# Expert gates turned once and spread from eight rows, and two small matmul groups cut into four column tiles

## The chip, the cores and the metric

One core of one Trainium2 chip runs the whole kernel. The metric is the time of one execution in device microseconds (us). Engines are named as the profile names them: PE is TensorE (matmuls), PEld its weight loads, DVE is VectorE, ACT is ScalarE, POOL is GpSimd, and SP is the engine that issues the transfers; SPq is SP's own queue of transfer instructions. A transfer (DMA) is carried by up to 16 DMA engines.

## The reference, cut to what matters

```python
x = layernorm(x)                       # x: (16, 512, 128) float32; xn below
# attention: 16 heads of 8, blocks of 64; block 0 sees all keys, the others a window of 3 blocks
# expert layer: each token is cut into 8 heads of 16 values, t = (xn @ Wm + bm).reshape(-1, 16)
w = softmax(t @ expert_emb)            # 16 experts
topw, topi = top_k(w, 2)
eo = gelu(t @ W1[e] + b1[e]) @ W2[e] + b2[e]      # for all 16 experts, hidden size 64
comb = (eo[topi] * topw).sum()
out = x + (attn @ Wo + bo) + (comb @ Wo_ffn + bo_ffn)
```

## The kernel before, in words

The 16 batches of 512 tokens are worked one after the other. A batch has two phases. In the **gelu phase** (`gelu_phase`) PE makes the hidden values of all experts (`hidden`, L923), ACT takes them through Gelu (L555), PE multiplies them by the second weights (`second`, L935), and DVE multiplies the result by the gates in place, in the tile `gated` (`gate_half`, L719). Beside it run the score chunks for the row maxima (L903, L687), the projections of the next batch, its routing logits (`logits`, L869), and the end of the batch before: turning the attention output (`turn_o`, `turn_back`) and the output projection (`project_out`, L1008 and L1009). In the **softmax phase** (`softmax_phase`) PE makes shifted scores (`shifted`, L959), ACT their exponentials (L540), PE adds up the expert outputs over the experts (`combine`, L945) and attends (`attend`, L975). DVE meanwhile works out the gates of the next batch (`route_first`, `route_second`, `route_gates`, L643 to L660), and at the end of the phase PE turns them (`turn_gates`, L878) and DVE copies them out of PSUM (`take_gates`, L668).

The gates come out of the routing as 512 tokens in four blocks of 128 partitions, and for each head and expert one value. The experts' outputs have 128 rows for half of one head: 8 experts by 16 output values. So a gate is needed once in each of 16 rows. The kernel gets there in two steps: `route_gates` writes each gate twice (`gate_two`, 1024 columns), eight transposes turn them into two banks (`s_bank` and `c_bank`), and two copies bring them to `gates`, 128 rows by two halves. There the rows of half a head are 16 rows (8 experts, each twice). `spread_gates` then issues 16 transfers on SP, one for each half of a head, and each writes the 128 rows of `gated[:, n, :]` from 16 rows of `gates`, each read 8 times.

All transfers of the kernel are issued by SP, in program order. In a batch these are: 16 gate transfers (L340); the store of the last output (L364); the load of x (L300); the row maxima of the first four head groups (`place_max(0)`, 6 transfers, L329); the restack of t (L306, 6); the maxima of the other four groups (`place_max(1)`, L329, 6); zeros (L312, 2); the restack of q (L315, 6) and of k (L321, 6); the load of the residual y (L347). Each group waits on SP for what it reads. The softmax phase's first `shifted` waits for `place_max(0)` to land (`m_in[0]`), its fifth for `place_max(1)`, the gelu phase's first score chunk for the restacks of q and k, and `gate_half(2k)` for gate transfers 2k and 2k+1. `uses` gives the order in which the four PSUM banks are claimed and freed.

Of the kernel before, what the change touches and what calls it, by code (L numbers as in the profile page):

```python
# [53 lines left out]
def key_range(i):  # L54

    if i == 0:
# [33 lines left out]

S, C, U, G = range(4)
PLACE = {"o0": U, "o1": G, "values": U, "back": G, "out": U, "xn": G, "t": U, "q": G, "k": U, "max0": G,
         "logits": G, "max1": S, "att0": U, "att1": G, "comb": C, "gates0": S, "gates1": C}


def place(use):
# [23 lines left out]

def uses_of_softmax(more):
    order = ["max1"] + [("sec", n) for n in range(PAIRS - LAG, PAIRS)] + ["comb", "att0"]
    return order + (["gates0", "gates1"] if more else [])


USES_FIRST = ["xn", "t", "logits", "q", "k", "gates0", "gates1"]
USES_LAST = ["att1", "o0", "o1", "back", "out"]


# [46 lines left out]
def program(nc, x, first, weights, rows, biases, w1b1, minus_d, zeros_d, out):  # L176
    with ExitStack() as ctx:
        def sb(name, shape, dt=F32):
            return ctx.enter_context(nc.sbuf_tensor(name, shape, dt))
# [46 lines left out]
        rt = [P, NT * FH * NE]  # L226
        z, z2 = (sb(n, rt) for n in ("z", "z2"))

        gate_two = sb("gate_two", [P, NT * 2 * P])
        pz, c1 = (gate_two[:, k * N:(k + 1) * N] for k in range(2))  # L230

        gates = sb("gates", [P, 2, N])
        one1, one2 = gates[:, 0, :], gates[:, 1, :]
        top = sb("top", [P, 8, NT * FH])

        t_st = [sb(f"t_st{p}", [FFN_ROWS + 3, FH, N], BF16) for p in range(2)]
# [58 lines left out]
        def _(sp):  # L295
# [35 lines left out]

            def spread_gates():

                sp.wait_ge(s_free, uses.full("gates0"))
                for n in range(2 * FH):
                    h, u = HEAD_ORDER[n // 2], n % 2
                    if n == 0:
                        sp.wait_ge(c_free, uses.full("gates1"))
                    r = 32 * (h % 4) + 16 * u
                    sp.dma_start(gated[:, n, :],  # L340
                                 gates[r:r + 16, h // 4, :].unsqueeze(1).broadcast_to([16, 8, N])).then_inc(
                                     gates_in[n // 2], 16)

            def load_y(b):
# [238 lines left out]
        def _(dve):  # L583
# [37 lines left out]
            def by_expert(t):  # L621
                return t[:, :].rearrange("p (r e) -> p r e", r=R)

            def per_head(k, spread=True):
                v = top[:, k, :]
                return v.unsqueeze(2).broadcast_to([P, R, NE]) if spread else v
# [24 lines left out]
            def route_gates():  # L651
                link(nc.vector.tensor_tensor(by_expert(c1), by_expert(one2), ranks, ALU.mult))
                keep_first(one2, 1)
                link(nc.vector.tensor_tensor(c1[:, :], one1[:, :], one2[:, :], ALU.add))
                dve.wait_ge(pz_ready, pz_s.up())
                link(nc.vector.tensor_reduce(per_head(4, False), by_expert(pz), AX.X, ALU.add))
                link(nc.vector.reciprocal(top[:, 5, :], top[:, 4, :]))
                link(nc.vector.tensor_tensor(z2[:, :], pz[:, :], c1[:, :], ALU.mult))
                twice = [P, R, NE, 2]
                nc.vector.tensor_tensor(gate_two[:, :].rearrange("p (r e k) -> p r e k", r=R, k=2),  # L660
                                        by_expert(z2).unsqueeze(3).broadcast_to(twice),
                                        per_head(5).unsqueeze(3).broadcast_to(twice),
                                        ALU.mult).then_inc(gate_ready, 1)

            def take_gates():
                for k in range(2):
                    dve.wait_ge(full[k], uses.full(f"gates{k}"))
                    nc.vector.tensor_copy(gates[:, k, :], banks[k][:, :]).then_inc(free[k], 1)  # L668

            def take_v():  # L670
                dve.wait_ge(u_full, uses.full("values"))
# [167 lines left out]
        def _(pe):  # L839
# [25 lines left out]
            def logits():  # L865
                pe.wait_ge(u_free, uses.full("t"))
                claim("logits")
                for j in range(NT):
                    ins = mm(g_bank[:, j * P:(j + 1) * P], t32[:, j * P:(j + 1) * P], emb_sb[:, :], start=True, stop=True)  # L869
                ins.then_inc(g_full, 1)  # L870

            def turn_gates():
                pe.wait_ge(gate_ready, gate_s.up())
                for k in range(2):
                    claim(f"gates{k}")
                    for j in range(NT):
                        at = (2 * j + k) * P
                        ins = nc.tensor.transpose(banks[k][:, j * P:(j + 1) * P], gate_two[:, at:at + P], ident[:, :])  # L878
                    ins.then_inc(full[k], 1)

            def values():

# [119 lines left out]
            def project_out():  # L1002
                pe.wait_ge(c_free, comb_free[0])
                pe.wait_ge(g_free, uses.full("back"))
                claim("out")
                for j in range(NT):
                    tok = slice(j * P, (j + 1) * P)
                    mm(u_bank[:, tok], combT[:, tok], wof_sb[:, :], start=True, stop=False)  # L1008
                    ins = mm(u_bank[:, tok], oT[:, tok], woa_sb[:, :], start=False, stop=True)  # L1009
                ins.then_inc(u_full, 1)  # L1010

            def softmax_phase(p, more):
# [165 lines left out]
```

## Time and profile before

| what | value |
|---|---|
| time of a run, median of 3 | 1109.26 us (1109.21 to 1112.82) |
| the profiled execution, its own time | 1105.66 us |
| its span, first to last instruction | 1103.6 us |
| PE busy | 993.5 us, 90% |
| DVE busy | 870.4 us, 79% |
| ACT busy | 796.4 us, 72% |
| POOL busy | 438.4 us, 40% |
| SP's transfers, share of 16 DMA engines | 54.4% |

Busy shares are averages over both phases. PE's is an upper limit, because matmuls are pipelined and their ends are modelled. Transfers are not an engine's busy time; they show in the queue's share and in the time that SP spends in its issue instructions.

### The profile page before, as it was taken

Reading aid. Unit: us, or ns where it says so; the run is one execution under the profiler, and the core shown is the slowest. Engines: PE = TensorE matmul, PEld = TensorE weight load, DVE = VectorE, ACT = ScalarE, POOL = GpSimd, SP = SyncE. Lnnn points to the kernel's source line nnn. Section 1 sums busy time; section 2 is a strip of 40 time slices with the busy share of each in tenths; the row PEclk is TensorE's granted clock in tenths of the full one; section 3 lists DMA queues with packets and bytes.
Section 4 is the critical chain, followed back from the end, with each engine's and each line's share of the span. In section 5 each row is a group of like instructions: output and inputs, shape, how many; then the busy total and the mean of one; then the engine's idle time right before and its main releaser. Section 6 shows DMA issues by size and latency. Waiting matters only on the chain.

```text
span 1103.6 us, 41270 instructions
## 1 busy us (share of the span) xinstructions
PE 993.5 (90%) x18240; PEld 484.9 (44%) x18240; DVE 870.4 (79%) x1536; ACT 796.4 (72%) x882; POOL 438.4 (40%) x411
## 2 busy tenths in 40 slices
PE   1498999989899898989989899998989989898996
PEld 0134435444453444435444443544445354443534
DVE  8787888777878877887887888777797887788671
ACT  0278687786868768687786868768686876868783
POOL 3543172623517153261724427163251715326121
PEclk9699999999999999999999999999999999999998
DMA  1664827457384655838456482745748465573730
GB/s 59 132 126 101 161 48 165 96 108 148 83 156 68 142 104 106 168 54 169 84 119 127 101 167 46 154 95 108 155 74 160 73 143 103 107 157 55 153 61 21
DMA packets 114171, 122.96 MB, mean 111 GB/s; under 512 B 19053, under 2 KB 80877, under 8 KB 113886
## 3 DMA queue, kind: packets, MB, share of 16 engines
q1 hardware_dynamic: 113994, 120.33, 54.4%
q8 instruction: 144, 2.36, 0.9%
q14 instruction: 33, 0.27, 0.1%
HBM read 10.24 MB, written 4.19 MB: 13 GB/s over the span
## 4 chain that ended last, share of the span: by engine, by line
PE 59%; DVE 29%; ACT 4%; issue 3%; POOL 3%; SPq 0%; DMA 0%; ACTq 0%; DVEq 0%; POOLq 0%
PE ring L923 13%; DVE part_max L687 7%; PE g_bank L935 7%; DVE gated L719 7%; PE u_bank L935 6%; PE chunks L903 6%; PE g_bank L975 4%; PE u_bank L975 4%; ACT arena L540 3%; PE ring L959 3%; PE u_bank L862 3%; POOL gated L461 2%; DVE v_dg L677 2%; DVE xn L612 2%; PE g_bank L869 2%
## 5 line engine op out<-in xcount | busy, mean ns | idle before, releaser
L555 ACT ACTIVATE arena<-ring 128x1024 f32<-128x1024 f32 x512 | 498.0, 1021 | 226.0 <-PE ring L923 225.9
L461 POOL TENSOR_TENSOR gated<-gated 128x512 f32<-128x512 f32 x128 | 174.6, 1364 | 430.7 <-DVE gated L719 428.3
L687 DVE TENSOR_REDUCE part_max<-chunks 128x16 f32<-128x1024 f32 (+1 forms) x256 | 278.7, 1089 | 67.8 <-PE chunks L903 64.8
L923 PE MATMUL ring<-t_st,w_st 99*32 99x512 bf16 x4096 | 276.9, 382 | 0.4 <-ACT arena L555 0.3
L540 ACT ACTIVATE arena<-ring 128x1024 f32<-128x1024 f32 (+1 forms) x256 | 217.2, 926 | 35.3 <-PE ring L959 35.1
L923 PEld LDWEIGHTS ring<-t_st,w_st 99*32 99x32 bf16 x4096 | 113.1, 96 | 188.1 <-issue 98.3
L935 PE MATMUL u_bank<-arena,weights 128*32 128x512 f32 x1024 | 136.6, 601 | 0.0
L935 PE MATMUL g_bank<-arena,weights 128*32 128x512 f32 x1024 | 135.7, 602 | 0.0
L959 PE MATMUL ring<-q_st,k_st 64*64 64x64 bf16 (+2 forms) x4096 | 100.5, 218 | 32.8 <-ACT arena L540 29.5
L719 DVE SCALAR_TENSOR_TENSOR gated<-g_bank,first,gated 128x512 f32<-128x512 f32 x128 | 95.8, 748 | 27.6 <-PE g_bank L935 26.5
L719 DVE SCALAR_TENSOR_TENSOR gated<-u_bank,first,gated 128x512 f32<-128x512 f32 x128 | 95.8, 749 | 25.7 <-PE u_bank L935 23.7
L959 PEld LDWEIGHTS ring<-q_st,k_st 64*64 64x64 bf16 x4096 | 69.4, 108 | 103.9 <-ACT arena L540 71.0
L903 PE MATMUL chunks<-k_st,q_st 64*64 64x192 bf16 (+1 forms) x2560 | 99.5, 248 | 9.0 <-DVE part_max L687 5.3
L903 PEld LDWEIGHTS chunks<-k_st,q_st 64*64 64x64 bf16 x2560 | 47.7, 105 | 118.2 <-issue 91.2
L470 POOL TENSOR_TENSOR y<-y,bo 128x128 f32<-128x128 f32 x64 | 27.2, 457 | 147.7 <-DMA y<-in_x 147.7
L975 PE MATMUL u_bank<-arena,v_dg 128*32 128x64 f32 (+3 forms) x1664 | 65.0, 293 | 0.0
L668 DVE COPY gates<-chunks 128x512 f32<-128x512 f32 x32 | 20.7, 686 | 53.1 <-PE chunks L878 53.1
L975 PE MATMUL g_bank<-arena,v_dg 128*32 128x64 f32 (+3 forms) x1664 | 57.9, 282 | 0.8 <-ACT arena L540 0.8
L975 PEld LDWEIGHTS u_bank<-arena,v_dg 128*32 128x32 f32 x1664 | 38.1, 112 | 21.1 <-issue 8.0
L945 PE MATMUL chunks<-gated,weights 128*32 128x512 f32 x256 | 35.7, 629 | 12.0 <-POOL gated L461 12.0
L975 PEld LDWEIGHTS g_bank<-arena,v_dg 128*32 128x32 f32 x1664 | 37.5, 110 | 15.1 <-issue 2.5
L935 PEld LDWEIGHTS u_bank<-arena,weights 128*32 128x32 f32 x1024 | 24.3, 108 | 30.9 <-issue 26.1
(112 smaller groups left out, 1144.0 us busy)
## 6 DMA issues: line engine op xcount, KB each, us to landing
gated<-gates SPq DMA_DIRECT2D x256, 256.0 KB, 5.5
t_st<-t_parts SPq DMA_DIRECT2D x96, 128.0 KB, 4.5
q_st<-q_parts SPq DMA_DIRECT2D x96, 128.0 KB
k_st<-k_parts SPq DMA_DIRECT2D x96, 128.0 KB, 2.7
xt<-in_x SPq DMA_DIRECT2D x16, 256.0 KB, 4.9
y<-in_x SPq DMA_DIRECT2D x16, 256.0 KB, 3.3
out<-y SPq DMA_DIRECT2D x16, 256.0 KB, 5.6
q_st<-m_parts SPq DMA_DIRECT2D x192, 4.0 KB, 1.7
```

Source lines behind the costliest of these rows:

```text
L461: nc.gpsimd.tensor_tensor(gated[:, 2 * j, :], gated[:, 2 * j, :], gated[:, 2 * j + 1, :], ALU.add).then_inc(halves_added, 1)
L540: nc.scalar.activation(prob_half[g // 4][:, g % 4, at:at + UNIT_WIDTH[n]], src, ACT.Exp).then_inc(prob_ready, 1)
L555: nc.scalar.activation(hid[:, gi % G_RING, :, :], ring[:, gi % 2, :, :], ACT.Gelu).then_inc(hid_ready, 1)
L687: nc.vector.tensor_reduce(part_max[:, g % 4, to:to + 2 * n].rearrange("p (a n) -> p a n", a=2), src, AX.X, ALU.max).then_inc(s_free, 1)
L719: nc.vector.scalar_tensor_tensor(gated[:, n, :], banks[at][:, :], b2col[:, n % 2:n % 2 + 1], gated[:, n, :], ALU.add, ALU.mult).then_inc(f ...
L862: ins = mm(banks[at][cols, :], weight[:, cols], xnT[:, :], start=True, stop=True)
L903: ins = mm((s_bank, c_bank)[crossed][HALF * half:HALF * (half + 1), col:col + width], q_st[p][rows, g, qb * BZ:(qb + 1) * BZ], k_st[p][row ...
L923: ins = mm(ring[32 * q:32 * (q + 1), gi % 2, a, :], w1_st[:, t * P + 32 * q:t * P + 32 * (q + 1)], t_st[p][:, h, :], start=True, stop=True)
L935: ins = mm(banks[at][32 * a:32 * (a + 1), :], w2_sb[:, t, :], hid[:, slot, a % 2, :], start=True, stop=True)
L945: ins = mm(c_bank[32 * q:32 * (q + 1), :], head_sum[:, group, :], gated[:, 8 * group + 2 * q, :], start=(group == 0), stop=(group == 1), s ...
L959: ins = mm(ring[HALF * half:HALF * (half + 1), n, bank, c0:c0 + width], k_st[p][rows, g, m * BZ:(m + 1) * BZ], q_st[p][rows, g, lo:lo + wi ...
L975: ins = mm(banks[at][32 * q:32 * (q + 1), lo:lo + width], v_dg[:, V_ORDER.index(m), 4 * grp + q, :], prob_half[grp][:, q, col + off:col + ...
```

## The change

1. The gates are made once: `route_gates` writes 512 columns into `c1`, `turn_gates` makes four transposes into `s_bank` alone, `take_gates` is one copy, and `gates` has 128 rows by 512. The use of `c_bank` for them is gone.
2. `spread_gates` still issues 16 transfers of 128 rows each, but each now reads 8 rows of `gates`, 16 times each.
3. `logits`: instead of four matmuls with 128 tokens as weights, sixteen with 32 tokens each, which write four groups of 32 partitions.
4. `project_out`: instead of eight matmuls with 128 tokens as weights, thirty-two with 32 tokens each, in the same way.

The tiles keep their places: `pz`, `c1`, `gates`, `one2` take the room of `gate_two` and the old `gates`.

```diff
-         "logits": G, "max1": S, "att0": U, "att1": G, "comb": C, "gates0": S, "gates1": C}
+         "logits": G, "max1": S, "att0": U, "att1": G, "comb": C, "gates": S}
...
             def spread_gates():
-                sp.wait_ge(s_free, uses.full("gates0"))
+                sp.wait_ge(s_free, uses.full("gates"))
                 for n in range(2 * FH):
                     h, u = HEAD_ORDER[n // 2], n % 2
-                    if n == 0:
-                        sp.wait_ge(c_free, uses.full("gates1"))
-                    r = 32 * (h % 4) + 16 * u
+                    r = NE * h + 8 * u
                     sp.dma_start(gated[:, n, :],
-                                 gates[r:r + 16, h // 4, :].unsqueeze(1).broadcast_to([16, 8, N])).then_inc(
+                                 gates[r:r + 8, :].unsqueeze(1).broadcast_to([8, FD, N])).then_inc(
                                      gates_in[n // 2], 16)
...
-                twice = [P, R, NE, 2]
-                nc.vector.tensor_tensor(gate_two[:, :].rearrange("p (r e k) -> p r e k", r=R, k=2),
-                                        by_expert(z2).unsqueeze(3).broadcast_to(twice),
-                                        per_head(5).unsqueeze(3).broadcast_to(twice),
-                                        ALU.mult).then_inc(gate_ready, 1)
+                nc.vector.tensor_tensor(by_expert(c1), by_expert(z2), per_head(5), ALU.mult).then_inc(gate_ready, 1)
 
             def take_gates():
-                for k in range(2):
-                    dve.wait_ge(full[k], uses.full(f"gates{k}"))
-                    nc.vector.tensor_copy(gates[:, k, :], banks[k][:, :]).then_inc(free[k], 1)
+                dve.wait_ge(s_full, uses.full("gates"))
+                nc.vector.tensor_copy(gates[:, :], s_bank[:, :]).then_inc(s_free, 1)
...
                 for j in range(NT):
-                    ins = mm(g_bank[:, j * P:(j + 1) * P], t32[:, j * P:(j + 1) * P], emb_sb[:, :], start=True, stop=True)
+                    for q in range(4):
+                        tok = slice(j * P + 32 * q, j * P + 32 * (q + 1))
+                        ins = mm(g_bank[32 * q:32 * (q + 1), j * P:(j + 1) * P], t32[:, tok], emb_sb[:, :],
+                                 start=True, stop=True)
...
                 pe.wait_ge(gate_ready, gate_s.up())
-                for k in range(2):
-                    claim(f"gates{k}")
-                    for j in range(NT):
-                        at = (2 * j + k) * P
-                        ins = nc.tensor.transpose(banks[k][:, j * P:(j + 1) * P], gate_two[:, at:at + P], ident[:, :])
-                    ins.then_inc(full[k], 1)
+                claim("gates")
+                for j in range(NT):
+                    ins = nc.tensor.transpose(s_bank[:, j * P:(j + 1) * P], c1[:, j * P:(j + 1) * P], ident[:, :])
+                ins.then_inc(s_full, 1)
...
                 for j in range(NT):
-                    tok = slice(j * P, (j + 1) * P)
-                    mm(u_bank[:, tok], combT[:, tok], wof_sb[:, :], start=True, stop=False)
-                    ins = mm(u_bank[:, tok], oT[:, tok], woa_sb[:, :], start=False, stop=True)
+                    for src, weight in ((combT, wof_sb), (oT, woa_sb)):
+                        for q in range(4):
+                            tok = slice(j * P + 32 * q, j * P + 32 * (q + 1))
+                            ins = mm(u_bank[32 * q:32 * (q + 1), j * P:(j + 1) * P], src[:, tok], weight[:, :],
+                                     start=(src is combT), stop=(src is oT), skip_group_check=True)
```

## Rows read from the trace of the kernel before

**Rows 1.** PE at the end of a batch (start us, us, what): turning the gates.

```profile
304.69 1.09 PE L878 MATMUL chunks<-first,gate_two 128*128 128x128 f32 x8
305.71 0.61 PE L923 MATMUL ring<-t_st,w_st 99*32 99x512 bf16 x8
```

**Rows 2.** PE: four transposes, the projection, the logits, each with its successor.

```profile
244.45 0.66 PE L990 MATMUL u_bank<-first,o_sb 128*128 128x128 f32 x4
245.04 1.08 PE L975 MATMUL g_bank<-arena,v_dg 128*32 128x64 f32 x32
...
258.96 0.49 PE L1008 MATMUL u_bank<-weights,combT 128*128 128x128 f32 x2
...
260.94 1.07 PE L935 MATMUL g_bank<-arena,weights 128*32 128x512 f32 x8
261.82 1.05 PE L923 MATMUL ring<-t_st,w_st 99*32 99x512 bf16 x16
...
279.99 1.13 PE L869 MATMUL g_bank<-first,t 128*128 128x128 f32 x8
281.05 1.06 PE L935 MATMUL u_bank<-arena,weights 128*32 128x512 f32 x8
```

**Rows 3.** DVE at the end of a batch; in brackets its idle time before.

```profile
305.38 1.29 DVE L668 COPY gates<-chunks 128x512 f32<-128x512 f32 x2 [3.04 <-PE chunks L878]
...
308.13 1.22 DVE L687 TENSOR_REDUCE part_max<-chunks 128x16 f32<-128x1024 f32 x1 [0.87 <-PE chunks L903]
```

**Rows 4.** SP's queue over one batch: start us, us spent issuing, transfers.

```profile
241.49 24.71 SPq L340 DMA_DIRECT2D gated<-gates  x16
266.25 1.60 SPq L364 DMA_DIRECT2D out<-y  x1
267.90 1.83 SPq L300 DMA_DIRECT2D xt<-in_x  x1
277.30 3.75 SPq L329 DMA_DIRECT2D q_st<-m_parts  x6
281.14 5.31 SPq L306 DMA_DIRECT2D t_st<-t_parts  x6
288.89 4.23 SPq L329 DMA_DIRECT2D q_st<-m_parts  x6
293.17 1.47 SPq L312 DMA_DIRECT2D q_st<-in_zeros  x2
294.68 4.69 SPq L315 DMA_DIRECT2D q_st<-q_parts  x6
299.42 3.86 SPq L321 DMA_DIRECT2D k_st<-k_parts  x6
303.32 1.76 SPq L347 DMA_DIRECT2D y<-in_x  x1
```

**Rows 5.** Packets of 258 to 266 us (spread alone), of 38.7 to 40.0 us (three-row transfers alone).

```profile
DMA packets 798, 1.46 MB, mean 182 GB/s; under 512 B 87, under 2 KB 87, under 8 KB 798
...
DMA packets 24, 0.10 MB, mean 76 GB/s; under 512 B 12, under 2 KB 12, under 8 KB 12
...
q1 hardware_dynamic: 24, 0.10, 19.3%
```

**Rows 6.** Two stretches of the spread: us, five engines busy, PEclk, DMA share, GB/s.

```profile
243.00:245.20 2.20, 1.84 (x40) 0.93 (x36) 2.17 (x9) 1.77 (x2) 1.44 (x4) 1.00 0.90 99
...
258.00:266.00 8.00, 8.00 (x120) 4.36 (x112) 5.60 (x11) 5.15 (x6) 1.27 (x1) 1.00 0.83 182
```

**Rows 7.** PE: the first shifted scores of the fourth and of the last batch.

```profile
287.65 0.80 PE L959 MATMUL ring<-q_st,k_st 64*64 64x128 bf16 x32
...
1070.87 0.79 PE L959 MATMUL ring<-q_st,k_st 64*64 64x128 bf16 x32
```

**Rows 8.** SP's queue, the first batch's spread; the page, median us from issue to landing.

```profile
47.38 22.42 SPq L340 DMA_DIRECT2D gated<-gates  x16
...
q_st<-m_parts SPq DMA_DIRECT2D x192, 4.0 KB, 1.7
```

More of the change, by code:

```diff
@@ L122, in uses_of_softmax @@
     order = ["max1"] + [("sec", n) for n in range(PAIRS - LAG, PAIRS)] + ["comb", "att0"]
-    return order + (["gates0", "gates1"] if more else [])
-USES_FIRST = ["xn", "t", "logits", "q", "k", "gates0", "gates1"]
+    return order + (["gates"] if more else [])
+USES_FIRST = ["xn", "t", "logits", "q", "k", "gates"]
 USES_LAST = ["att1", "o0", "o1", "back", "out"]
@@ L227, in program @@
         z, z2 = (sb(n, rt) for n in ("z", "z2"))
[L229 to L233, printed above, removed]
+        pz, c1, gates, one2 = (sb(n, [P, N]) for n in ("pz", "c1", "gates", "one2"))
+        one1 = gates
         top = sb("top", [P, 8, NT * FH])
```

## The prediction

> **What bounds the kernel now.** I read the page first: PE is busy 90% of the span (table above), so anything taken off PE is worth looking for on the path. Then the chain of work that ended last over one batch: it runs mostly through PE, with short stays on DVE (row maxima, gates) and ACT. Then PE's timeline, to see what each changed group costs from its own start to the start of its successor. There the reader is to see that PE goes from one group into the next with hardly a gap [rows 1, 2], while DVE waits 3.04 us for the turned gates and 0.87 us again for the first score chunk [rows 3].
>
> Last I read SP's queue, because the change touches what SP sends. Per batch, the 16 gate transfers take 24.71 us to issue and all others together 1.60 + 1.83 + 3.75 + 5.31 + 4.23 + 1.47 + 4.69 + 3.86 + 1.76 = 28.50 us [rows 4]. That is 53.2 us of a batch of (1070.87 - 287.65) / 12 = 65.27 us (the fourth and the last are 12 apart) [rows 7]. The other 12 us are three waits for data: 269.73 to 277.30, 286.45 to 288.89, 305.08 to 306.74 [rows 4]. So SP is not the bound now, but it is the nearest one, 12 us behind PE, and its queue is in order: whatever the spread takes longer, the small transfers behind it get later.
>
> **The parts on PE.** Turning the gates takes 305.71 - 304.69 = 1.02 us for eight transposes; four take 245.04 - 244.45 = 0.59 [rows 1, 2]: 0.43 saved. DVE's single copy instead of two and the 512-column product instead of the 1024-column one (some 0.6 us each) come off an engine that waits for PE at this place [rows 3], so they are costed at nothing; without that cover they would be worth 1.2 us a batch. Logits: 281.05 - 279.99 = 1.06 us. No row shows them in four column tiles; the nearest stream of the same length (512 columns, 128 rows deep, float32, four tiles) is L935 with 261.82 - 260.94 = 0.88 [rows 2]: 0.18 saved. Projection: 260.94 - 258.96 = 1.98 us; twice the length in four tiles would be about 2 x 0.87 = 1.74: 0.24 saved. Bounds for the two tiled groups together: nothing, and 0.6. In sum 0.43 + 0.18 + 0.24 = 0.85 us a batch, 12.8 over 15 batches, and about 1 us in prologue and tail: 13.8 us, with the bounds 7 and 17. This is what the change gives if nothing stands in its way.
>
> **The gate transfers.** They are still 16 of 128 rows of 2 KB. What changes is the shape of the source: 8 rows read 16 times, not 16 rows read 8 times. Does this change how many of the 16 DMA engines carry one? The packets answer by a sign that each transfer leaves. From 258 to 266 us only the spread runs: 798 packets, of which 87 are tiny ones (under 512 B) and 711 are data, that is 5.55 transfers of 128; 87 / 5.55 = 16 tiny packets per transfer, one for each of its 16 source rows [rows 5]. From 38.7 to 40.0 us only transfers of three rows of 8 KB run: 12 data packets, four transfers, and 12 tiny ones, three per transfer; and the queue is busy at 19.3%, which is 3 of 16 engines (18.75%) [rows 5]. Those three-row transfers stand in line for three engines while thirteen are idle. So the number of engines follows the number of rows in the slowest dimension, and I take 8 engines for the new spread.
>
> Weighed against the Trainium skill, "DMA: Bandwidth & Descriptors", section "Why a DMA increments its semaphore by 16 and not by 1": the number of engines is the largest number up to 16 that divides the slowest dimension of both sides, and only these engines post a completion. By that rule it would be 8 here, and rows 5 agree with it at 3 and at 16; a source of 8 rows is in no row.
>
> Eight engines have twice the packets each. The spread keeps its engines busy already: DMA share 0.83 at 182 GB/s in its fastest stretch, 0.90 at 99 GB/s just after it has begun [rows 6]. So its pace is the engines', not SP's: SP alone needs 3.75 / 6 = 0.63 us for a transfer [rows 4], and the spread takes T = 24.71 / 16 = 1.54. With half the engines at the same rate each, T = 3.09 us. Bounds: at the fastest stretch's rate without a pause, an engine moves 182 / (16 x 0.83) = 13.7 GB/s, and 262144 B over eight take 2.39 us; at the rate of the first stretch, 99 / (16 x 0.90) = 6.9 GB/s, 4.76 us. I take 3.09, the doubling of a whole spread, because that spread contains both kinds of stretch.
>
> The price by the skill alone: "SBUF — State Buffer", section "Door 1: The DMA port swizzle", gives 27.2 GB/s for a port and puts 16 such rows on four ports, 8 on two. Alone, a new transfer would then take 262144 / 54.4 GB/s = 4.8 us (an estimate from that page). The 99 GB/s of the first stretch fit its 109 for four ports; the 182 later exceed it, since several transfers with other rows are then in flight.
>
> **Where the time goes.** What is late next is `place_max(0)`, behind the spread, the output store and the load of x. It lands at spread start + 16 T + 1.60 + 1.83 + 3.75 + 1.7 [rows 4, 8]; PE needs it 287.65 - 241.49 = 46.2 us after the spread's start [rows 4, 7]. That holds only up to T = 2.33. With T = 3.09 it lands at 58.3, 12 us late. PE stands at L959, and everything queued on PE behind it stands too: `second`, `combine`, `attend`, the next gates. From there SP never catches up within the batch. `place_max(0)` has landed at a time S; SP has run since S - 1.7, and issues t, the second maxima, zeros, q, k and y, 21.3 us in all, so it is free again at S + 19.6, while PE's turned gates are there at S + 18.4 (305.38 and half of 1.29, less 287.65) [rows 3, 7]. The gates do not set the next spread; SP does. A batch therefore lasts 16 T + 28.5 = 77.9 us, against 65.3. The threshold is 16 T + 28.5 = 65.3, T = 2.30.
>
> The sum: the first spread starts at 47.38, and the first batch's softmax phase at 47.38 + 16 T + 1.83 + 3.75 + 1.7 = 54.7 + 16 T = 104.1 [rows 4, 8]. 15 batches of 77.9 make 1168.9. From the last one's softmax phase to the end of the span 1103.6 - 1070.87 = 32.7 [rows 7]. Span 1305.7, against 1103.6. The profiled execution was 2.1 longer than its span, and the median of the runs is 3.6 above that execution: 1311 us. As a formula, 520.6 + 256 T. PE's savings don't show in it, since PE waits anyway.
>
> **The rivals.**
> - *The transfers still use 16 engines*, because 128 rows are written and the engines are given by these. For it: the destination is the same. Against: three-row transfers never spread further. Then all of the 13.8 us are left: 1109.3 - 13.8 = 1095.5 us.
> - *Eight engines, but a lighter load for each*: with half the engines reading at once they hinder one another less. It decides at T = 2.30: below that the longer spread lies in SP's 12 us of waits and the result is 1095 to 1100. It would take more than the fastest stretch's rate without any pause (2.39), so it gets little.
> - *Eight engines in step*, all the time at the first stretch's rate: T = 4.76, 520.6 + 1218.6 = 1739 us. For it: the first 2.2 us of a spread. Against: now, that passes.
> - *The column tiles gain nothing or cost*: at most some 6 us in either direction, and nothing where SP is the bound.
>
> **How the numbers follow.** Chances: forecast with T between 2.42 and 3.86 80%; T above that 5%, T from 2.33 to 2.42 1%; transfers still on 16 engines 11%; T below 2.28 2%, and a tie between 1%. The range is the formula at 2.42 and 3.86, 1140 to 1510 us, a little wider than the pace bounds below and short of the in-step case above. No change within 0.5% (some 5.5 us, about what a measurement of this kernel can tell) needs T within 0.05 us of the threshold. Slower 86%, same 1%, faster 13%.
>
> **What would show it.** Right: the issue row of the spread grows from 24.7 to about 49 us; tiny packets are 8 per transfer; DMA share during the spread is about 0.45; PE's wait for the maxima of `m_parts` before L959, now absent in mid-kernel, is some 10 us a batch; SP has no idle time. In it, the turned gates take 0.59 us on PE, logits about 0.88, projection about 1.74. Wrong: the spread's issue row stays near 25 us (first rival), or is below 37 (second).

## The result, and the profile after

The kernel became slower. Four runs of each:

| what | before | after |
|---|---|---|
| median (lowest to highest), us | 1111.04 (1109.21 to 1114.34) | 1272.90 (1271.45 to 1278.33) |
| ratio after to before, 95% interval | | 1.146 (1.141 to 1.151) |
| profiled execution / its span, us | 1105.66 / 1103.6 | 1271.45 / 1269.3 |
| PE busy, us | 993.5 (90%) | 1015.4 (80%) |
| mean granted clock of PE | 0.982 | 0.925 |

A time given for a kernel is the median of all its executions; a ratio is estimated with those left out that took over 1.5% more than the fastest of the same kernel, and so is not the quotient of two medians.

The chain of work that ended last shows at once what kind of change this is. Before it ran through PE and DVE:

```profile
PE 59%; DVE 29%; ACT 4%; issue 3%; POOL 3%; SPq 0%; DMA 0%; ACTq 0%; DVEq 0%; POOLq 0%
```

The same part of the page of the changed kernel:

```profile
SPq 52%; PE 19%; DVE 12%; DMA 8%; issue 3%; ACT 3%; POOL 2%; ACTq 0%; DVEq 0%; POOLq 0%
```

SP's queue went from nothing to half of the path. This is its queue over one batch (the fourth), with the same columns as [rows 4] (start us, us spent issuing, transfers):

```profile
273.14 42.60 SPq L335 DMA_DIRECT2D gated<-gates  x16
315.78 3.38 SPq L359 DMA_DIRECT2D out<-y  x1
319.21 3.84 SPq L297 DMA_DIRECT2D xt<-in_x  x1
323.09 4.01 SPq L326 DMA_DIRECT2D q_st<-m_parts  x6
327.20 3.86 SPq L303 DMA_DIRECT2D t_st<-t_parts  x6
331.11 5.11 SPq L326 DMA_DIRECT2D q_st<-m_parts  x6
336.27 1.50 SPq L309 DMA_DIRECT2D q_st<-in_zeros  x2
337.81 4.72 SPq L312 DMA_DIRECT2D q_st<-q_parts  x6
342.57 4.12 SPq L318 DMA_DIRECT2D k_st<-k_parts  x6
346.74 0.59 SPq L342 DMA_DIRECT2D y<-in_x  x1
347.93 45.30 SPq L335 DMA_DIRECT2D gated<-gates  x16
```

The spread takes 42.60 us where it took 24.71 [rows 4], 2.66 us for one of its transfers instead of 1.54. Each row begins within 0.1 us of the end of the one above it, up to the last, which begins 0.6 us later: the three waits of 12 us in [rows 4] are gone. From one spread to the next it is 347.93 - 273.14 = 74.8 us. Over the whole run the spread takes 40.8 to 46.0 us to issue, 44.1 in the mean (2.76 for a transfer), and the distance from spread to spread is 73.0 to 78.2, 75.6 in the mean, against 65.3.

That last gap of 0.6 us is larger in other batches. SP's own list of waits (us in total, times, longest) says what it waits for:

```profile
SPq L335 <- DVE gates L658: 22.7, 11, 3.8
```

In 11 of 15 batches the gates are ready only after SP is free. So SP has some idle time left, and what ends it is the copy of the gates by DVE.

PE meets this at the first shifted scores, as in [rows 7]. PE's timeline in the same batch, with its idle time in brackets:

```profile
320.17 0.39 PE L905 MATMUL chunks<-first,mx 128*32 128x64 f32 x4
328.29 1.06 PE L950 MATMUL ring<-q_st,k_st 64*64 64x128 bf16 x32 [7.74 <-DMA q_st<-m_parts]
329.29 1.93 PE L926 MATMUL g_bank<-arena,weights 128*32 128x512 f32 x8
330.99 1.94 PE L926 MATMUL u_bank<-arena,weights 128*32 128x512 f32 x8
...
335.69 1.07 PE L936 MATMUL chunks<-gated,weights 128*32 128x512 f32 x8
```

Two things stand in it. PE waits 7.74 us for the row maxima of `m_parts`. And after this wait `second` takes 1.93 us, not the 1.07 that the same group takes in [rows 2]. The windows of the wait and of what follows say why (columns as in [rows 6]):

```profile
319.90:328.30 8.40, 0.64 (x9) 0.48 (x9) 1.72 (x5) 2.19 (x2) 1.17 (x1) 0.76 0.38 80
328.30:335.70 7.40, 7.40 (x122) 2.92 (x122) 4.24 (x6) 3.56 (x5) 1.65 (x1) 0.58 0.88 110
335.70:347.00 11.30, 9.50 (x286) 5.66 (x284) 7.52 (x12) 10.53 (x14) 1.65 (x1) 1.00 0.50 133
```

The granted clock is 0.58 for 7.4 us: most of that stretch at the lower of its two levels, 1.2 GHz, until it is back at 2.4 GHz. Before it rose again PE had worked through; before it fell PE had stood idle.

The waits of the changed kernel for this change, from the list of waits (us in total, times, longest):

```profile
PE ring L950 <- DMA q_st<-m_parts: 123.8, 20, 9.6
...
DVE gated L709 <- DMA gated<-gates: 31.9, 28, 3.7
...
PE u_bank L878 <- DVE gated L709: 24.0, 16, 1.9
```

The first makes 123.8 / 16 = 7.7 us a batch. The third follows from the second: the first gate pair of a batch lands too late for `gate_half`, DVE stands, and PE behind it, 24.0 / 16 = 1.5 us a batch.

What a single transfer left behind, from 284 to 314 us, where only the spread runs:

```profile
DMA packets 1533, 3.02 MB, mean 101 GB/s; under 512 B 92, under 2 KB 92, under 8 KB 1528
```

1528 - 92 = 1436 data packets are 11.2 transfers of 128, so each has 92 / 11.2 = 8.2 tiny ones, where [rows 5] had 16. The DMA share in the same 30 us is 0.46:

```profile
284.00:314.00 30.00, 27.85 (x483) 13.19 (x478) 23.21 (x36) 20.36 (x23) 14.03 (x13) 1.00 0.46 101
```

The groups that the change touched on PE, each with its successor (the prediction's three terms): turned gates 347.10 - 346.51 = 0.59 us, logits 313.88 - 313.00 = 0.88.

```profile
313.00 1.08 PE L861 MATMUL g_bank<-first,t 128*32 128x128 f32 x32
313.88 1.07 PE L926 MATMUL u_bank<-arena,weights 128*32 128x512 f32 x8
...
346.51 0.66 PE L869 MATMUL chunks<-first,c 128*128 128x128 f32 x4
347.10 0.62 PE L914 MATMUL ring<-t_st,w_st 99*32 99x512 bf16 x8
```

### The profile page after: what moved, and what is told of

The parts are those of the page before. It is cut to its first block, busy times and chain, and to the rows that moved or that the text cites. A ratio compares the mean times of both kernels' runs of the same rounds, so it can differ in the third digit from the quotient of the medians.

```text
span 1269.3 us, 43412 instructions
## 1 busy us (share of the span) xinstructions
PE 1015.4 (80%) x19328; PEld 487.8 (38%) x19328; DVE 852.5 (67%) x1520; ACT 797.2 (63%) x882; POOL 438.9 (35%) x411
## 4 chain that ended last, share of the span: by engine, by line
SPq 52%; PE 19%; DVE 12%; DMA 8%; issue 3%; ACT 3%; POOL 2%; ACTq 0%; DVEq 0%; POOLq 0%
SPq L335 37%; DMA gated<-gates 7%; SPq L326 6%; DVE gated L709 3%; PE g_bank L926 3%; SPq L297 3%; PE ring L950 3%; PE u_bank L966 3%; ACT arena L535 3%; PE ring L914 2%; SPq L359 2%; DMA q_st<-m_parts 2%; PE u_bank L926 1%; PE chunks L936 1%; POOL gated L456 1%
## 5 line engine op out<-in xcount | busy, mean ns | idle before, releaser
L914 PE MATMUL ring<-t_st,w_st 99*32 99x512 bf16 x4096 | 281.1, 385 | 1.0 <-issue 1.0
L950 PE MATMUL ring<-q_st,k_st 64*64 64x64 bf16 (+2 forms) x4096 | 102.9, 229 | 146.9 <-DMA q_st<-m_parts 123.8
L914 PEld LDWEIGHTS ring<-t_st,w_st 99*32 99x32 bf16 x4096 | 116.5, 97 | 189.1 <-issue 99.1
L950 PEld LDWEIGHTS ring<-q_st,k_st 64*64 64x64 bf16 x4096 | 74.0, 116 | 223.4 <-DMA q_st<-m_parts 135.7
L926 PE MATMUL g_bank<-arena,weights 128*32 128x512 f32 x1024 | 151.5, 666 | 0.0
L926 PE MATMUL u_bank<-arena,weights 128*32 128x512 f32 x1024 | 147.1, 639 | 0.0
L465 POOL TENSOR_TENSOR y<-y,bo 128x128 f32<-128x128 f32 x64 | 27.2, 457 | 159.0 <-DMA y<-in_x 159.0
L658 DVE COPY gates<-chunks 128x512 f32<-128x512 f32 x16 | 11.1, 692 | 62.6 <-PE chunks L869 62.6
L926 PEld LDWEIGHTS u_bank<-arena,weights 128*32 128x32 f32 x1024 | 28.2, 117 | 41.2 <-issue 38.2
```

What stands on the lines that cost most here:

```text
L914: ins = mm(ring[32 * q:32 * (q + 1), gi % 2, a, :], w1_st[:, t * P + 32 * q:t * P + 32 * (q + 1)], t_st[p][:, h, :], start=True, stop=True)
L926: ins = mm(banks[at][32 * a:32 * (a + 1), :], w2_sb[:, t, :], hid[:, slot, a % 2, :], start=True, stop=True)
L950: ins = mm(ring[HALF * half:HALF * (half + 1), n, bank, c0:c0 + width], k_st[p][rows, g, m * BZ:(m + 1) * BZ], q_st[p][rows, g, lo:lo + wi ...
```

## The experiments

So far everything fits the prediction's account: eight engines, each as fast as before, hence a spread of twice the length (or nearly). But the account has two halves. That the longer spread in SP's queue makes the batches longer is in the rows above. That the *number of engines* makes the spread slow is only an inference. The twelve runs take this apart. Ratios are against the kernel before in the same series, with 95% intervals.

### Eight engines alone

**shape8**: the kernel before, whose transfers read every second of their 16 rows, 16 times each (gates stand there twice, so the data are the same).

```diff
-                                 gates[r:r + 16, h // 4, :].unsqueeze(1).broadcast_to([16, 8, N])).then_inc(
+                                 gates[r:r + 16:2, h // 4, :].unsqueeze(1).broadcast_to([8, 16, N])).then_inc(
```

> The kernel before with one thing changed: each gate transfer reads every second one of its 16 source rows (the rows are pairs of equal ones), 8 rows read 16 times each. Gates are still made twice, turned with eight transposes, and nothing is tiled. Theory, the number of DMA engines follows the source's 8 rows: 8 tiny packets per transfer, DMA share in the spread near 0.45, 16 transfers issued in 42 to 46 us instead of 24.7, time 1265 to 1285 us, as with the whole change. Rival, the source lies on too few rows' places (8 neighbouring rows instead of 16): here the 8 rows span the same 16 places as before, so the time would be near 1111. In between, issue time of 32 to 40 us: both have a part.

Measured: 1110.72 us, ratio 1.0007 (0.9979 to 1.0034). No loss. The window in mid-spread and the packets of the same stretch, 250 to 264 us:

```profile
250.00:264.00 14.00, 13.40 (x204) 7.03 (x200) 11.94 (x22) 7.96 (x9) 1.43 (x2) 1.00 0.50 158
```

```profile
DMA packets 1128, 2.22 MB, mean 158 GB/s; under 512 B 63, under 2 KB 63, under 8 KB 1125
```

Share 0.50 and 63 tiny packets for 8.3 transfers, 7.6 each: eight engines. But they move 158 GB/s, which is 158 / (16 x 0.50) = 19.8 GB/s each; in the changed kernel it is 101 / (16 x 0.46) = 13.7. The spread took 26.76 us to issue:

```profile
243.04 26.76 SPq L340 DMA_DIRECT2D gated<-gates  x16
```

The spread took 2 us of SP's spare 12 more, and the time did not change. So the forecast had the number of engines right, and its step from half the engines to twice the time wrong.

### Each part alone

**tiles_only**: the kernel before with only the two groups in four column tiles. **once_no_tiles**: the changed kernel without them.

```diff
-                for j in range(NT):
-                    ins = mm(g_bank[:, j * P:(j + 1) * P], t32[:, j * P:(j + 1) * P], emb_sb[:, :], start=True, stop=True)
+                for j in range(NT):
+                    for q in range(4):
...
```

> The kernel before with only the four-tile logits and output projection. By the terms of the prediction: logits 1.06 to 0.88, projection 1.98 to 1.74 us, 0.42 a batch, with prologue and tail 6.3 to 7 us in all: 1111.0 - 6.5 = 1104.5. Rival, the tiles gain nothing on the path because a wait on DVE follows at once: 1111.

Measured: 1096.04 us, ratio 0.9883 (0.9847 to 0.9918): 1.2% less time, and 8 us below what was expected. An undisturbed batch (one with PE's clock granted in full and no wait beyond the usual ones) lasts 64.81 us against 65.24, so 0.43 less; the two tiled terms of the prediction are 0.18 + 0.24 = 0.42. That is 6.5 us over 15 batches. The spans of the two profiled executions differ by 1103.6 - 1094.4 = 9.2; most of the rest goes with PE's clock: before, 3 of the first 14 batches contain a stretch like the one below (not in the changed part) and last 66.75 us instead of 65.24; this kernel has one, and its mean clock is 0.994 instead of 0.982. Why it has fewer is not shown.

```profile
430.00:435.00 5.00, 5.00 (x152) 3.14 (x147) 2.72 (x4) 3.06 (x4) 0.00 (x0) 0.76 0.71 193
```

> The changed kernel without the column tiles (logits and projection as before). Theory, SP's queue sets the length of a batch, so what PE saves is waited away: 1271 to 1276 us, no difference that can be measured from the changed kernel. Rival, PE's 0.4 us a batch count also here: 1279.

Measured: 1268.63 us, ratio 1.1407 (1.1341 to 1.1473), which can't be told from the changed kernel (1.141 to 1.151). The saving on PE is there in tiles_only and is waited away here. The whole loss lies in how the gates are made and spread.

### The placement of the eight rows

What differs between shape8 and the changed kernel is where the eight rows lie: every second row, or side by side.

**near8**: the kernel before, each transfer reading eight rows side by side.

```diff
-                                 gates[r:r + 16, h // 4, :].unsqueeze(1).broadcast_to([16, 8, N])).then_inc(
+                                 gates[r:r + 8, h // 4, :].unsqueeze(1).broadcast_to([8, 16, N])).then_inc(
```

> The kernel before with one thing changed: each gate transfer reads the first 8 of its 16 source rows, 16 times each, so 8 neighbouring rows instead of every second of 16. The gates of four of each eight experts are left out and those of the other four stand in their place, so only its time says something. The number of DMA engines is 8, as in the run that read every second row (1110.7 us). First theory, 8 engines are enough to make the loss: it would be about 1111 like that run, since it has the same 8 engines. New theory, what counts is how many rows lie side by side: each engine's rate falls from about 20 to about 14 GB/s, the spread takes 42 to 46 us to issue, time 1265 to 1280 us, the whole loss of the change.

Measured: 1287.23 us, ratio 1.1556 (1.1498 to 1.1614). One index apart from shape8, and the whole loss is there, even a little more than the 1280 expected at most. Window from 290 to 315 us, in mid-spread (the traced execution took 1295.15 us, the longest of the four):

```profile
290.00:315.00 25.00, 24.64 (x350) 10.83 (x342) 19.27 (x31) 17.79 (x20) 12.89 (x12) 1.00 0.45 89
```

The same eight engines (share 0.45), now at 89 / (16 x 0.45) = 12.4 GB/s each. Transfers that follow each other begin at rows 0, 16, 64, 80 here, and at 0, 8, 32, 40 in the changed kernel. The wider steps between transfers don't help (89 GB/s here, 101 there): what counts are the rows within one.

**spread_by_pool**: the changed kernel, with the 16 transfers issued by GpSimd from its own queue.

```diff
-                    sp.dma_start(gated[:, n, :],
+                    pool.dma_start(gated[:, n, :],
...
```

> The changed kernel, but the 16 gate transfers are issued by GpSimd, two ahead of the residual add and the others spread through the gelu phase; VectorE waits for the last gate transfer before it overwrites the gates. The source stays 8 neighbouring rows. Theory, transfers wait in the DMA engines for the source rows, whoever issues: 1255 to 1310. Rival, the low eight engines are the trouble and GpSimd's transfers use others in turn: 1095 to 1150. GpSimd's time for writing descriptors may delay its own sums and add to either.

Measured: 1278.21 us, ratio 1.1526 (1.1472 to 1.1579). The window in mid-spread:

```profile
275.00:300.00 25.00, 20.03 (x403) 11.48 (x399) 16.73 (x36) 13.41 (x14) 9.93 (x16) 0.91 0.87 100
```

Share 0.87: nearly all 16 engines are busy, from another queue and another issuing engine, and together they move 100 GB/s, as the eight did: twice the engines at half the rate. This run differs in more than the number of engines (its packets are larger, as the last section shows), so by itself it is the weaker witness. With near8 and shape8 it fits from both sides: half the engines on spaced rows lose nothing, and nearly twice the engines on adjacent rows gain nothing.

**rows_apart**: the changed kernel, but with the columns of `c1` in such an order that the eight rows of a transfer lie four apart (DVE writes the product in two instructions).

```diff
-                    r = NE * h + 8 * u
+                    r = 32 * (h // 2) + 2 * (h % 2) + u
...
-                                 gates[r:r + 8, :].unsqueeze(1).broadcast_to([8, FD, N])).then_inc(
+                                 gates[r:r + 29:4, :].unsqueeze(1).broadcast_to([8, FD, N])).then_inc(
```

> The changed kernel with the gates' rows in another order: the 8 rows that one transfer reads lie 4 apart (VectorE's last product writes its columns in that order, in two instructions). Gates still turned once, 8 rows read 16 times, all tiles kept. New theory, the source rows' places set the pace: with rows 4 apart the engines no longer hinder one another, each moves 20 GB/s or more, a transfer takes 1.3 to 1.6 us, SP's waits are back, and what PE saves counts: 0.43 + 0.43 us a batch less than before, 1107.7 - 13.8 = 1094, or 1090 if fewer stretches run at half clock. First theory, 8 engines at a given rate: 1270.

> The kernel rows_apart once more, beside the next one. Batch length without a stretch at half clock 64.38 us, as before; 1095 to 1103 us, ratio 0.990 to 0.994, according to how many stretches run at half clock.

Measured: 1102.63 us, ratio 0.9931 (0.9902 to 0.9960), and in another series 1101.66, 0.9906 (0.9873 to 0.9940). The change with its rows moved takes 0.7% and 0.9% less time than the kernel before, a small gain but outside the intervals; the 1094 us expected were missed by 8. Nor is it shown to be better than the column tiles alone, which had 1096.04 us and 0.9883, though its undisturbed batch is shorter (64.38 us against 64.81, 0.43 for the gates that are turned once). SP spent 17.71 us on this spread; that looks like a pace far above that of before, but it isn't one. SP's row, and the windows of the same spread:

```profile
241.95 17.71 SPq L335 DMA_DIRECT2D gated<-gates  x16
```

```profile
248.00:252.00 4.00, 4.00 (x77) 1.97 (x81) 3.95 (x8) 3.14 (x4) 0.00 (x0) 1.00 0.53 144
...
268.00:272.00 4.00, 4.00 (x60) 1.37 (x52) 2.63 (x4) 2.80 (x4) 2.79 (x3) 1.00 0.53 161
272.00:276.00 4.00, 4.00 (x66) 1.83 (x66) 2.60 (x4) 3.45 (x5) 3.59 (x4) 1.00 0.09 26
```

The engines go at about 150 GB/s, and work until 272 us (on the spread, and on the store and the load behind it), long after SP has issued the last gate transfer at 259.66. Here SP ran ahead of them, and the length of its issue row is not the engines' pace. In the other kernels above it is: 16 transfers of 262144 B at 101 GB/s would take 41.5 us (issue row 42.60), at 158 GB/s 26.5 (26.76). Why SP is held back in those and not here is open.

### How much of it fits

**quarter_near8** and **half_near8**: the kernel before, with every fourth or every second transfer reading eight rows side by side (the cut is of the first; the second has `n % 2`).

```diff
+                    rows, times = (gates[r:r + 8, h // 4, :], 16) if n % 4 == 3 else (gates[r:r + 16, h // 4, :], 8)
...
+                                 rows.unsqueeze(1).broadcast_to([P // times, times, N])).then_inc(
```

> The kernel before with every fourth gate transfer reading 8 neighbouring rows 16 times, the others 16 rows 8 times (the gates of four of each eight experts are wrong in a quarter of them, so only its time says something). In the run with every second one the spread took 39.5 us to issue, 2.47 us a transfer, and the time was 1207 us. With every fourth I expect 31 to 34 us, 1.95 to 2.1 a transfer. By the threshold of the prediction (2.30) that lies in SP's waits: within 6 us of the kernel before. If the threshold is lower than that, because the waits are not all usable: 1130 to 1160.

> The kernel before with every second gate transfer reading 8 neighbouring rows 16 times, the others 16 rows 8 times (the gates of four of each eight experts are wrong in half of them, so only its time says something). By the threshold of the prediction, a transfer may take up to 2.30 us on average before SP sets the length of a batch. With 1.54 and 2.75 the mean is 2.15: the spread takes 34 us to issue and lies in SP's waits, 1108 to 1118 us. Rival, any lengthening of the spread shows at once: halfway, about 1190.

Measured: 1110.94 us, ratio 1.0003 (0.9970 to 1.0035), and 1206.65 us, ratio 1.0857 (1.0811 to 1.0902). The spreads in SP's queue, first a quarter, then a half:

```profile
242.62 29.61 SPq L341 DMA_DIRECT2D gated<-gates  x16
```

```profile
261.40 39.52 SPq L341 DMA_DIRECT2D gated<-gates  x16
```

T is 1.85 and 2.47 us. The second missed: eight of the slow transfers among eight of before should have given less. They cost more than their share. But the two runs bracket the prediction's threshold of 2.30: 5 us more of spread cost nothing, 15 us more cost 1206.65 - 1109.26 (the median of before in that series) = 97.4 us, 6.5 a batch. The prediction's 16 T + 28.5 - 65.3 would be 2.7 a batch: past the threshold more is lost than the formula has. Part of it is that SP waits for late gates again, in 14 batches, 2.1 us in each (us in total, times, longest):

```profile
SPq L338 <- DVE gates L669: 29.5, 14, 4.3
```

### Another way round SP's queue

**max_by_act**: the changed kernel, with `place_max(0)` issued by ACT, one transfer after each of six Gelus, so that it is no longer queued behind the spread.

```diff
-                place_max(0, p)
+                m_s.up()
...
+                    if 25 <= gi < 31:
+                        place_max(0, p, gi - 25)
```

> The changed kernel, but the first row maxima (six small transfers) are issued by ScalarE in the gelu phase, one after each of six Gelu instructions, not by SP behind the spread; VectorE waits for the last gate transfer before it overwrites the gates. Theory, the delay comes from standing in SP's queue behind the spread, the store and the load: the wait before the first shifted scores is gone; SP then needs 43.5 + 31.0 - 4.0 = 70.5 us a batch instead of 74.5, and what is late next are the second maxima or the restacks: 15 x 4 us less, about 1210 us, with 3 to 5 us more where ScalarE's issuing shows. Rival, the DMA engines themselves are the limit, whoever issues: 1273 or within 10 us of it. Second rival, only the first maxima matter and SP catches up in the softmax phase: 1110 to 1130.

Measured: 1301.72 us, ratio 1.1739 (1.1681 to 1.1798): slower still, and outside all three expectations, so the theory of the order on SP alone falls. ACT's queue in one batch, then PE's and SP's waits over the whole run (us in total, times, longest):

```profile
324.88 2.81 ACTq L516 DMA_DIRECT2D q_st<-m_parts  x1
...
327.81 2.81 ACTq L516 DMA_DIRECT2D q_st<-m_parts  x1
```

```profile
PE ring L963 <- DMA q_st<-m_parts: 116.9, 16, 8.9
...
SPq L335 <- DVE gates L670: 120.9, 15, 9.4
```

One issue holds ACT for 2.81 us here (3.56 in another batch), where SP needs 3.75 / 6 = 0.63 [rows 4], and a small transfer from ACT lands 6.3 us after its issue in the median, where it took 1.7 before [rows 8]. PE's wait stays. SP now stands idle 120.9 / 15 = 8.1 us a batch, waiting for the gates, and the kernel is slower all the same: SP is not what bounds it here. "SP's queue is late" is thus only the front of the matter. What repeats is a loop: the spread, the maxima behind it, PE's softmax phase, the gates, the next spread. The figures fit small transfers that wait, whoever sends them, while the spread still occupies its eight engines (DMA share 0.46 from 324.7 to 327.7 us). The remedy that the runs show is a spread from spaced rows, and not another sender.

### The cover on DVE, and a version better than both

**product_twice**: the kernel before, with the gates' product made twice on DVE.

```diff
+                link(nc.vector.tensor_tensor(gate_two[:, :].rearrange("p (r e k) -> p r e k", r=R, k=2),
...
```

> The kernel before with VectorE's last gate product (1024 columns, 1.27 us) done twice in a row. By the prediction, VectorE's part of making the gates is covered, since it waits 3 us for the turned gates afterwards: no difference, within 4 us of the kernel before. Rival, VectorE's work counts: 15 x 1.27 = 19 us slower.

Measured: 1111.39 us, ratio 0.9995 (0.9962 to 1.0028). DVE's idle time before the copy [rows 3] shrinks from 3.04 to 1.78 us and takes the 1.2 us in:

```profile
240.12 1.29 DVE L672 COPY gates<-chunks 128x512 f32<-128x512 f32 x2 [1.78 <-PE chunks L882]
```

**rows_apart_combine**: rows_apart with `combine(1)` moved behind the shifted scores of the sixth group, since PE waits for POOL where it stood:

```profile
298.26 1.06 PE L941 MATMUL chunks<-gated,weights 128*32 128x512 f32 x8 [0.80 <-POOL gated L456]
```

```diff
+                        pe.wait_ge(prob_ready, prob_s.at(8))
+                    if g == 5:
                         combine(1)
-                        pe.wait_ge(prob_ready, prob_s.at(8))
```

> The kernel rows_apart with the second sum over the experts (combine(1)) moved from ahead of the first attention group to the next head group, behind its shifted scores. There PE waited 0.8 us a batch for GpSimd's last halves, and ScalarE waited with it. If that wait is on the path: 0.7 us a batch, 15 x 0.7 = 10 us less than rows_apart, about 1090; and fewer gaps, so fewer stretches at half clock. Rival, ScalarE's table load at the end of the phase sets the phase's length anyway: no difference.

Measured: 1094.62 us, ratio 0.9851 (0.9807 to 0.9895), the lowest of all, though its interval overlaps with that of tiles_only, and 7.0 us less than rows_apart in the same series. That wait is gone, and an undisturbed batch lasts 63.85 us instead of 64.38 (65.24 in the kernel before), 8.0 us over 15. A wait of 1.11 us for ACT ahead of it stays. The expected "fewer stretches at half clock" did not come: 10 of the first 14 batches have one in its trace (65.0 to 66.3 us), against 5 in rows_apart and 3 in the kernel before.

## Why the prediction was right, and where it was not

**The outcome and the path from a long spread to a long batch: right.** 1272.9 us lies in the range, 3% under the forecast of 1311. The spread lengthens on SP, the transfers behind it get late, PE stands at the first shifted scores, and SP's 12 us of waits shrink to 22.7 / 15 = 1.5 a batch. PE's saving by the tiles is present and worthless: once_no_tiles takes as long, while in tiles_only the same tiles bring 1.2%. Why the spread is long was wrong, and so was one step of the path; both follow.

**The step that failed: "with half the engines at the same rate each, T = 3.09 us".** The number of engines was read rightly from the three-row transfers and wrongly made the cause. Eight engines on every second row move 19.8 GB/s each and cost nothing (shape8, 1.0007); sixteen on the same neighbouring rows move 100 GB/s in all (spread_by_pool). The pace follows the rows that one transfer reads: side by side 89 to 101 GB/s, every second 158, four apart about 150. The prediction set this aside in the rival "eight engines, but a lighter load for each" with a chance of 2%. For shape8 that rival would have been the truth; that the forecast came out was luck, because the changed kernel has, besides fewer engines, adjacent rows. Even the rate of one engine fits by coincidence: 13.7 GB/s in the changed kernel, and 13.7 in the fastest stretch of before, from which the working took its bound of 2.39 us, while the same eight engines do 19.8 in shape8. T was forecast 0.33 us too long, 3.09 for a measured mean of 2.76: what there was to measure was no doubling, but the rate of a shape that the trace of before didn't contain.

The lead was there. The Trainium skill, "SBUF — State Buffer", section "Door 1: The DMA port swizzle", says that bandwidth depends on how many ports the partitions of a transfer reach, at 27.2 GB/s each, and by its table eight neighbouring rows reach two, every second row four. The prediction gave that price (54.4 GB/s, 4.8 us) and let it stand beside an argument on engines. The runs agree with the order of 2 and 4 ports, and their measured ratio, 158 to 89 or 101, is 1.6 to 1.8 for the page's 2. Its figures are for one transfer, and here several are in flight: their total of 89 to 101 GB/s is well over 54.4, so the 4.8 us that come of it are no measure for this spread. Rows four apart would reach eight ports by that table, and are no faster than four (about 150 GB/s against 158); what limits them is not shown by any run.

**T, and what the sum left out.** The formula 520.6 + 256 T gives 1226 us at the measured mean of 2.76, so the measured time is some 46 us above it. In SP's count that is one term: from spread to spread everything but the spread takes 75.6 - 44.1 = 31.5 us, not 28.5, and 15 x 3.0 = 45 us. The two sizes, T too long by 5.3 us a batch and the rest too short by 3.0, in part cancel; that too helped the forecast. The 3.0 us are:

- The other transfers were costed at their old 28.50 us. They take 29.5 in the mean, 31.1 in the batch shown above: there the store and the load directly behind the spread take 3.38 + 3.84 us instead of 1.60 + 1.83 [rows 4], while the engines are still busy (DMA share 0.47 from 316 to 319 us, 0.70 from 319 to 321).
- SP waits for the gates, 1.5 us a batch. The prediction says "The gates do not set the next spread; SP does", from SP free 19.6 us after the maxima land and the gates ready at 18.4. Now SP ends at 347.33, 19.0 after 328.29, and the spread starts at 347.93, 0.6 later, behind DVE's copy of the gates; in 11 of 15 batches it is so, by up to 3.8 us. This step of the prediction failed.
- Some 0.5 us are the small gaps between the rows of SP's queue.

What makes the gates late is, at least in part, a term that the prediction did not have: PE runs at its lower clock after the long wait. From the start of the first shifted scores to the start of the last group of twelve behind the first `combine`, the same instructions take 337.37 - 328.29 = 9.08 us and took 294.67 - 287.65 = 7.02 before [rows 7]: 2.06 us. The last row of each, after first:

```profile
337.37 0.42 PE L950 MATMUL ring<-q_st,k_st 64*64 64x64 bf16 x12 [0.26 <-ACT arena L535]
...
294.67 0.42 PE L959 MATMUL ring<-q_st,k_st 64*64 64x64 bf16 x12 [0.21 <-ACT arena L540]
```

Seen from PE, the same batch closes with other terms: 65.24 + 7.7 (mean wait for the maxima) + 2.06 (clock, as in this batch) + 1.5 (first gate pair, which the prediction did not name as late) - 0.85 (saved) = 75.7 us, the mean from batch to batch. These are the same microseconds as in SP's count, told from the other side, and are not added to it.

One slip of the working has no consequence: it calls its range of T "a little wider than the pace bounds below", but its lower end of 2.42 lies above the bound of 2.39.

**The terms on PE.** Turned gates 0.59, logits 0.88, as written. The projection, 293.98 - 292.21 = 1.77, was forecast at 1.74:

```profile
292.21 0.43 PE L1001 MATMUL u_bank<-weights,combT 128*32 128x128 f32 x8
...
293.98 1.04 PE L926 MATMUL g_bank<-arena,weights 128*32 128x512 f32 x8
```

In rows_apart, where nothing hides them, an undisturbed batch is 65.24 - 64.38 = 0.86 us shorter, for a forecast of 0.85. The prediction's first rival, had the spread cost nothing more, promised 1095.5; rows_apart reached 1102. In its trace 5 of the first 14 batches contain a stretch at the lower clock, against 3 before, and two more last 65.8 and 65.9 us at the full clock.

**DVE.** Costed at nothing behind a wait of 3.04 us; product_twice shows the cover to hold for 1.2 us.

**The threshold.** T = 2.30, with runs on both sides at 1.85 (no loss) and 2.47 (8.6%).

## What to carry to other kernels

When a transfer's source shrinks to fewer rows, look at where these rows lie and not only at how many there are: eight rows read 16 times cost 15.6% of the kernel side by side and nothing when every second row was read. Before you compute a slow-down from "half the engines", find a row in which the engines, and not what they read from, are the limit. And where a queue is nearly full, give all that stands behind a longer transfer its longer duration too, and ask what the lower clock after PE's wait makes late in its turn: here it was the gates, and with them the next spread.

## What the runs showed of the hardware, not expected

- Engines of a broadcast transfer that reads adjacent rows are busy (share 0.45 of 16, all of their eight) and slow, 12 to 14 GB/s each; the same engines do 19.8 on spaced rows. A busy share alone does not say whether the engine or its source is the limit.
- The transfers that GpSimd issued ran on nearly all 16 engines (share 0.87) from sources of eight rows, where SP's ran on eight; whether each of them does, or only several together, is not shown. They also leave far more tiny packets, 736 of 1333 in 25 us, where the changed kernel has 92 of 1533, and larger ones for the data, 2.50 MB in 593, 4.2 KB each, where there it is 3.02 MB in 1436, 2.1 KB each:

```profile
DMA packets 1333, 2.50 MB, mean 100 GB/s; under 512 B 736, under 2 KB 736, under 8 KB 1329
```

- The issue of a transfer of 4 KB held ACT for up to 3.56 us while the spread's engines were busy; on SP it took 0.63 us with the engines idle (DMA share 0.02 from 277 to 279 us in the kernel before).
- PE's lower clock is not only behind long waits: in the kernel before, waits of 1.1 us for ACT and 0.8 us for POOL in the softmax phase are followed in 3 of the first 14 batches by a stretch such as the one at granted 0.76 above, and such a batch is 1.5 us longer. The other batches have the same waits and no such stretch, and rows_apart_combine, without the second wait, has more of them; what decides is open. It bears on by how much two kernels differ that save the same time on PE.
